# One masking instruction per attention unit, with the statistics of a unit split in two and a GpSimd step moved

### Which function is being tuned?

```python
N, C, T, H, CHUNK = 16, 256, 2048, 8, 64
def layer(x, ctx, mask, W_in, b_in, W_out, b_out):
    q, k, v = split(ctx.transpose(0, 2, 1) @ W_in.T + b_in, 3)     # in chunks of 64 times, heads of 32
    s = einsum('bnqhd,bnkhd->bnhqk', q, k) / sqrt(32)
    s = s + where(mask_of_key > 0, 0, -1e9)
    o = einsum('bnhqk,bnkhd->bnqhd', softmax(s), v)
    y = ((o @ W_out.T + b_out).transpose(0, 2, 1) * mask) + x
    mu, var = mean(y, axis=time), var(y, axis=time)
    return (y - mu) * rsqrt(var + 1e-5)
x = layer(x, ctx, mask, weights of layer 0)
x = layer(x, ctx, mask, weights of layer 1)
```

### What does the change do?

VectorE masks all 2048 columns of a unit's scores in one instruction, ahead of both maxima; before, each half of 1024 columns was masked just ahead of its own maximum. The count on `masked` goes up by two at once. The two tiles of the statistics in a unit, which stood together behind the second inversion, are split: one stands ahead of the sum of the second half, one behind the second inversion (the unit at a batch boundary that aggregates keeps its order). On GpSimd `key_neg` of the next block is made behind both divisions; before, it stood ahead of the first.

```diff
--- before.py
+++ after.py
@@ -664,20 +664,20 @@
                                                in1=by_chunk(hi[:, g, :].bitcast(f32)), op0=ALU.add,
                                                op1=ALU.subtract).then_inc(o_lo_stored, 1)
 
-            def mask_scores(u, l, hf):
+            def mask_scores(u, l):
                 dve.wait_ge(scores_filled, u + 1)
                 dve.wait_ge(key_neg_ready, SIDES * ((u - l) // 2 + 1) if isinstance(u, int) else u - l + SIDES)
 
                 if exists(u - 2, UNITS):
                     dve.wait_ge(softT_moved[l], 64 * (u - l))
-                nc.vector.tensor_tensor(soft[l][:, :, hf].rearrange("p s r c g k -> p s r (c g k)"),
-                                        scored[:, :, :, hf].rearrange("p r s x k -> p s r (x k)"),
-                                        key_neg[:, :, hf].rearrange("p s c g k -> p s (c g k)").unsqueeze(2)
-                                        .to_broadcast([P, SIDES, ROW_TILES, HALF_PAIRS * KT * SQ]),
-                                        ALU.add).then_inc(masked, 1)
+                nc.vector.tensor_tensor(soft[l][:, :, :, :, :, :, :].rearrange("p s f r c g k -> p (s f) r (c g k)"),
+                                        scored.rearrange("p r s f x k -> p (s f) r (x k)"),
+                                        key_neg[:, :, :, :, :, :].rearrange("p s f c g k -> p (s f) (c g k)").unsqueeze(2)
+                                        .to_broadcast([P, SIDES * HALVES, ROW_TILES, HALF_PAIRS * KT * SQ]),
+                                        ALU.add).then_inc(masked, 2)
 
             def maxima(u, l, hf):
-                dve.wait_ge(masked, 2 * u + hf + 1)
+                dve.wait_ge(masked, 2 * u + 2)
                 nc.vector.reduce_max(top[:, l, hf, :], per_softmax(soft[l], hf), AX.XY).then_inc(topped, 1)
 
 
@@ -713,8 +713,8 @@
                                                 ALU.subtract, ALU.mult)
                 r.then_inc(done, 1)
 
-            def statistics(l, i, b):
-                for m in range(KT):
+            def statistics(l, i, b, *tiles):
+                for m in tiles or range(KT):
                     nc.vector.bn_stats(stats[l][:, m, b, :], res[:, i % RES_RING, m, :]).then_inc(stats_done[l], 1)
 
 
@@ -745,9 +745,17 @@
                 r = i - 1
                 before = b is not None
 
-                def layer1_statistics():
+                def layer1_statistics(*tiles):
                     dve.wait_ge(res1_added, r - LAG)
-                    statistics(1, r - LAG - 1, added)
+                    statistics(1, r - LAG - 1, added, *tiles)
+
+
+                def one_tile(l, m):
+                    if l == 1 and before:
+                        dve.wait_ge(x_added, r + 1)
+                        statistics(0, r, b, m)
+                    if l == 0 and added is not None and done is None:
+                        layer1_statistics(m)
 
                 for l in layers:
                     u = 2 * i + l
@@ -755,8 +763,8 @@
                         aggregate(0, done)
                     if exists(u - 1, UNITS):
                         transpose_soft(u - 1, 1 - l)
+                    mask_scores(u, l)
                     for hf in range(HALVES):
-                        mask_scores(u, l, hf)
                         maxima(u, l, hf)
                     if exists(u - 2, UNITS):
                         for g in range(KT):
@@ -768,13 +776,10 @@
                             layer1_statistics()
                             aggregate(1, done - 1)
                         means_and_variances(done, 0, 1 if added is None else LAYERS, done)
+                    one_tile(l, 0)
                     sums(u, l, 1)
                     invert(u, l, 1)
-                    if l == 1 and before:
-                        dve.wait_ge(x_added, r + 1)
-                        statistics(0, r, b)
-                    if l == 0 and added is not None and done is None:
-                        layer1_statistics()
+                    one_tile(l, 1)
                     if before:
                         if l == 1 and recycled:
 
@@ -829,8 +834,8 @@
             transpose_soft(u - 1, 0)
             for g in range(KT):
                 store_o_lo(u - 2, 1, g)
+            mask_scores(u, 1)
             for hf in range(HALVES):
-                mask_scores(u, 1, hf)
                 maxima(u, 1, hf)
             for g in range(KT):
                 store_o_lo(u - 1, 0, g)
@@ -949,12 +954,12 @@
                         add_residual(i - 2 - LAG)
                     for hf in range(HALVES):
                         shift(u, l, hf)
-                    if l == 1 and exists(i + 1, BLOCKS):
-                        make_key_neg(i + 1)
                     divide(u, l, 0)
                     if l == 0 and after is not None:
                         after()
                     divide(u, l, 1)
+                    if l == 1 and exists(i + 1, BLOCKS):
+                        make_key_neg(i + 1)
                     if l == 0 and exists(i + 1, BLOCKS):
                         split_ctx_lo(i + 1)
```

### What did one profiled run look like?

One profiled execution on the slowest core, in us unless ns is written; L12 is line 12 of the kernel. 1 busy time (PEld: TensorE's weight loads), 2 busy tenths in 40 slices (PEclk: granted clock), 3 DMA queues, 4 the chain that ended last, 5 costly groups with the idle time before them and its releaser, 6 DMA issues. The chain is left out here.

```text
span 1960.8 us, 95017 instructions
## 1 busy us (share of the span) xinstructions
PE 1869.9 (95%) x40460; PEld 1591.7 (81%) x40460; DVE 1788.2 (91%) x2042; ACT 1130.8 (58%) x1596; POOL 1577.4 (80%) x872
## 2 busy tenths in 40 slices
PE   8999999999999999999999999999999999999973
PEld 6888888888888888888888888888888888888862
DVE  5899999999999999999999999999999999999976
ACT  4455556655665565665656656556556556556543
POOL 5778888888788888888888888888888888888863
PEclk9999999999999999999999999999999999999986
DMA  4444445555455455455455455455555555555542
GB/s 122 109 131 123 113 126 145 134 144 137 127 146 142 123 147 144 121 150 141 121 148 142 121 149 136 130 146 134 135 144 130 141 135 137 132 144 136 145 120 108
DMA packets 147659, 262.58 MB, mean 134 GB/s; under 512 B 55985, under 2 KB 57265, under 8 KB 147633
## 3 DMA queue, kind: packets, MB, share of 16 engines
q1 hardware_dynamic: 147440, 261.72, 50.4%
q10 hardware_dynamic: 192, 0.52, 0.1%
HBM read 94.38 MB, written 33.55 MB: 65 GB/s over the span
## 5 line engine op out<-in xcount | busy, mean ns | idle before, releaser
L905 POOL TENSOR_TENSOR soft<-soft,top 128x1024 f32<-128x1024 f32 x256 | 490.6, 1919 | 266.4 <-DVE top L681 266.3
L910 POOL TENSOR_TENSOR soft<-soft,inv_total 128x1024 f32<-128x1024 f32 x256 | 487.2, 1917 | 63.1 <-DVE inv_total L695 62.7
L536 ACT ACTIVATE v<-proj 128x512 f32<-128x512 f32 x256 | 138.7, 593 | 442.9 <-PE att L454 441.4
L691 DVE TENSOR_REDUCE total<-soft 128x16 f32<-128x1024 f32 x256 | 311.0, 1215 | 56.0 <-ACT soft L542 55.8
L687 DVE STREAM_TRANSPOSE soft<-soft 128x2048 f32<-128x2048 f32 x128 | 295.4, 2308 | 45.2 <-POOL soft L910 45.2
L681 DVE TENSOR_REDUCE top<-soft 128x16 f32<-128x1024 f32 x256 | 312.4, 1220 | 8.8
L673 DVE TENSOR_TENSOR soft<-scores,key_neg 128x1024 f32<-128x1024 f32 x256 | 307.6, 1201 | 5.9 <-PE scores L436 5.8
L329 PE MATMUL proj<-ctx_hi,w_in_lo 128*128 128x512 f32 x898 | 289.7, 404 | 4.7 <-POOL ctx_lo L900 3.8
L542 ACT ACTIVATE soft<-soft 128x1024 f32<-128x1024 f32 x256 | 270.8, 1058 | 38.8 <-POOL soft L905 33.7
L329 PE MATMUL proj<-ctx_hi,w_in_hi 128*128 128x512 f32 x898 | 282.0, 395 | 0.0
L329 PE MATMUL proj<-ctx_lo,w_in_hi 128*128 128x512 f32 x898 | 281.6, 394 | 0.0
(11 more groups left out here) (81 smaller groups left out, 3277.9 us busy)
## 6 DMA issues: line engine op xcount, KB each, us to landing
softT<-soft SPq DMA_DIRECT2D x1020, 128.0 KB, 2.4
x_raw<-x_dram SPq DMA_DIRECT2D x64, 512.0 KB, 5.6
out_dram<-res SPq DMA_DIRECT2D x64, 512.0 KB, 2.7
ctx_raw<-ctx_dram SPq DMA_DIRECT2D x63, 512.0 KB, 4.5
mask_bc<-mask_dram SPq DMA_DIRECT2D x64, 256.0 KB, 3.6
key_mask<-mask_dram SPq DMA_DIRECT2D x128, 64.0 KB, 3.1
res<-w_in_t_dram SPq DMA_DIRECT2D x3, 256.0 KB, 5.9
res<-w_in_t_dram SPq DMA_DIRECT2D x1, 768.0 KB, 6.8
```

The lines of the kernel that those rows point to most:

```text
L691: nc.vector.reduce_sum(total[:, l, hf, :], per_softmax(soft[l], hf), AX.XY).then_inc(totalled, 1)
L905: nc.gpsimd.tensor_tensor(by_side(soft[l], hf), by_side(soft[l], hf), per_key(top[:, l, hf, :]), ALU.subtract).then_inc(shifted, 1)
L910: nc.gpsimd.tensor_tensor(by_side(soft[l], hf), by_side(soft[l], hf), per_key(inv_total[:, l, hf, :]), ALU.mult).then_inc(divided, 1)
```

### How long did it take before?

| | before |
|---|---|
| median of 3 runs | 1965.03 us (1964.45 to 1968.94) |
| the profiled execution, time | 1962.59 us |
| the profiled execution, span | 1960.8 us |
| TensorE matmul busy | 1869.9 us (95%) |
| VectorE busy | 1788.2 us (91%) |
| GpSimd busy | 1577.4 us (80%) |
| ScalarE busy | 1130.8 us (58%) |
| granted TensorE clock, mean | 0.986 |

### Did it help?

The edit cost 2.6% of the run time.

The changed kernel takes 2016.86 us (2015.9 to 2017.8) against 1964.74 us for the kernel before on the same chip: ratio 1.0262, 95% interval 1.0247 to 1.0278. It is 52 us slower. The profiled execution has a span of 2016.0 us, at a mean granted clock of 0.983 (0.986 before).

A forecast was written before the change was run, and what follows sets the result against it. TensorE was taken to pace the kernel, VectorE close behind. A block becomes 29.05 + 2 x 0.25 = 29.55 us, 0.3 us more; over 62 blocks +19 us, batch boundaries about even: 1984 us, range 1962 to 2004.

The forecast's parts named there:

- the mechanism: On TensorE's path: the later first maximum delays first shift, first exponential and query store, leaving 0.15 to 0.3 us wait a unit.
- how much VectorE could recover: Ahead of the mask: at most 0.83 us of the delay, from the scores' end (726.49) to the mask's start (727.32).
- the first maximum's delay: On VectorE: the first maximum starts about 1.1 us later after the mask's start, as a second half is masked first.
- a margin of 0.12 us: On TensorE: the query store ends at 733.42, the second half of the values begins at 733.54.
- The saving of one instruction less: On VectorE: joining two masks of 1.18 us saves perhaps 0.1 us of issue a unit.
- The other two edits: Moved key_neg removes most of a 0.63 us wait every second unit; one statistics tile fills VectorE's wait before the second sum.
- its floor: TensorE's time for a block if the removed waits let it run unhindered: 29.05 us.
- VectorE's own loop: VectorE's period comes out near 14.7 us a unit, as the first sum now waits for its exponential.
- The batch boundaries: Where one batch meets the next: about even, adding nothing to the +19 us of the 62 blocks.

### Why was the prediction wrong?

The direction and the mechanism were right; the size was not: 1984 us and at most 2004 were forecast, 2016.86 us were measured.

- **The main cause of the outcome.** Masking all 2048 columns first starts the first maximum 2.32 us after the mask's start instead of 1.22. The shift, the first exponential and the query store follow in a row, and TensorE waits for that store ahead of the second half of the values: 42.3 us of visible waits against 6.2 before, and 30.08 us a block against 29.24. Put back in halves, with all else of the change kept, the mask gave 1947.7 us. With an output tile placed between TensorE's halves of the values, the single mask kept, the wait fell to 0.2 us and the time to 1969.3 us; the same move gained only 8 us where the mask stood in halves. The row of the first maximum before, behind the mask that starts at 727.32:

```profile
728.54 1.22 DVE L681 TENSOR_REDUCE top<-soft 128x16 f32<-128x1024 f32 x1
```

- **The step that failed: how much VectorE could recover.** The forecast took the first maximum's delay as 1.1 us (measured: 2.32 - 1.22 = 1.10), and set against it "at most" 0.83 us, the gap between the scores' end and the mask's start. It used nearly all of that bound. The gap held two things: the time by which VectorE came late, and the time by which the mask starts behind the scores even when VectorE is waiting. Measured from the scores' start, the mask moved from 2.41 to 1.87 us in the unit whose rows the forecast used, so 0.54 us were recovered, and from 1.99 to 1.79 in the other unit, only 0.20. In the changed kernel VectorE waits for the scores, idle for 0.20 to 0.29 us, and still starts its mask 0.21 to 0.29 us after their modelled end (with the mask in halves 0.04 and 0.22 us, by turns). TensorE had a margin of 0.12 us between the query store's end and the second half of the values. So the new delay is 1.10 - 0.54 - 0.12 = 0.44 us in the first of the two units, where 0.15 to 0.3 had been written. The rows show 0.51 us (9.14 against 8.63 from the scores' start), as TensorE now starts 0.05 us behind the store's end; and the next pair of matmuls starts 0.34 us behind that first one, where 0.24 is normal. The unit takes 15.04 us instead of the forecast's 14.77 (half of 29.55).
- **The second unit was not worked out.** The sum took one unit's margin (0.12 us) and one unit's gap for both. In the other unit the margin before was 0.41 us (the query store ended at 718.62, the values' second half began at 719.03), but only 0.20 us was recovered. Its second half of the values starts 9.06 us after the scores, 0.44 us later than the 8.62 before, and its period comes to 15.05 us as well. From the timelines of that unit, before and then after:

```profile
710.41 1.58 PE L436 MATMUL scores<-k,q 32*64 32x64 f32 x128 [0.28 <-DVE masked_out L702]
...
712.40 1.18 DVE L673 TENSOR_TENSOR soft<-scores,key_neg 128x1024 f32<-128x1024 f32 x1
...
717.94 0.68 ACT L529 ACTIVATE q<-proj,bias_q 128x512 f32<-128x512 f32 x1
...
719.03 0.40 PE L329 MATMUL proj<-w_in_lo,ctx_hi 128*128 128x256 f32 x2
```

```profile
703.52 1.58 PE L436 MATMUL scores<-k,q 32*64 32x64 f32 x128
...
705.31 2.29 DVE L673 TENSOR_TENSOR soft<-scores,key_neg 128x2048 f32<-128x2048 f32 x1 [0.20 <-PE scores L436]
...
711.85 0.67 ACT L529 ACTIVATE q<-proj,bias_q 128x512 f32<-128x512 f32 x1
...
712.58 0.51 PE L329 MATMUL proj<-w_in_lo,ctx_hi 128*128 128x256 f32 x2 [0.25 <-ACT q L529]
```

- **The saving of one instruction less was counted on the wrong side.** Some 0.1 us a unit was expected. VectorE's busy time for masks did fall, 307.6 to 292.6 us, but two masks of 1024 columns in the same place took 1994.2 us, so joining them cost 22.7 us. The first maximum can start on its half while the second mask ends; behind the joined mask it waits for all of it. With two masks, making the first maximum wait for both cost 16.7 us, and moved it 0.12 us later. The Trainium skill, "VectorE: DVE Perf Modes", section "The DRAIN you can't avoid", tells of a run in which a semaphore after each VectorE instruction cost nothing. Here a wait for the instruction right before, in place of a wait for the one before that, cost those 0.12 us, and the measurement decides. By the same section of the Trainium skill a next VectorE instruction that isn't held starts earlier. The trace agrees: with the mask in halves, a maximum of 1.22 us was followed after 1.14 us by the next instruction (727.37 to 728.51).
- **What held.** The other two edits do help: with the mask in halves they gain 17 us (1964.6 to 1947.7). A block then takes 28.94 us from scores to scores, slightly below the 29.05 us that the forecast gave TensorE as its floor. VectorE's own loop was put near 14.7 us a unit, and it measures 14.67 where TensorE no longer waits for the query store. The batch boundaries were called about even and gain some 0.3 us each.
- **The sum.** 0.84 us a block over 62 blocks would be 52 us, the measured difference, but that it fits so well is luck: with what the batch boundaries give back it is 0.77 us a block, and the start and the end of the span lose more. The forecast had 0.3 us a block. By runs: -17.0 us for the two other edits, +46.5 us for the place of the first maximum, +22.7 us for joining, together +52.2 us. These parts hold in this order only: with the single mask alone the kernel took 2048.4 us, so on top of it the other two edits give back 31.5 us.

### What carries over to other kernels?

Ask of a fused instruction when its first consumer can start, not only what it costs: where a loop through several engines has little margin, a result that came 1.1 us later outweighed the 15 us of busy time saved. A gap between a producer's end and a consumer's start is not all slack; take from a row where the consumer really waited how short the gap can get, and work out every unit of the period. Where a loop binds, the cheapest cure may be on the waiting engine: here one reordered tile on TensorE gave back 47.6 of 52 us.

### What did the runs show of the hardware?

A wait of one VectorE instruction for the instruction right before it cost 0.12 us (2.39 against 2.27 us from the first mask to the first maximum). A mask of 2048 columns started 1.79 and 1.87 us after the start of the scores that it waited for, masks of 1024 columns 1.62 and 1.81 us after, although the transpose ahead of the mask ended at the same moment in all of them (1.54 to 1.60 us after the scores' start); what makes the difference was not found.
